# Row sums of two of the four chunks of attention heads taken from the exponentials, and a new order

**Profile.** The page is one execution under the profiler, slowest core; times in us unless marked ns, Lnnn a source line. Parts: engine busy times, 40 slices in busy tenths (PEclk is TensorE's granted clock), DMA queues, the critical chain, the costliest instruction groups (busy, mean ns, idle before and its releaser), DMA issues.

```text
span 134.8 us, 2512 instructions; the slowest of 8 cores (134.1 to 134.8 us)
## 1 busy us (share of the span) xinstructions
PE 127.8 (95%) x844; PEld 103.9 (77%) x844; DVE 86.6 (64%) x212; ACT 95.9 (71%) x235; POOL 105.4 (78%) x109
## 2 busy tenths in 40 slices
PE   7999899999999999999999999999999999999950
PEld 1765666667888889898899899888999889875740
DVE  0054888576422467777867777788897878727852
ACT  3003897877898899999788887999987544425472
POOL 7000499899999999999999999999999999940000
PEclk9999999999999999999999999999999999999996
DMA  4766999999976864765775774774675200000002
GB/s 128 166 184 169 286 286 204 371 275 316 355 233 187 277 194 158 284 170 175 277 182 187 258 209 151 270 226 134 263 231 165 85 0 0 0 0 5 0 0 78
DMA packets 5682, 24.06 MB, mean 178 GB/s; under 512 B 675, under 2 KB 1955, under 8 KB 3366
## 3 DMA queue, kind: packets, MB, share of 16 engines
q1 hardware_dynamic: 5382, 23.75, 56.8%
q10 hardware_dynamic: 288, 0.15, 0.4%
HBM read 23.64 MB, written 0.26 MB: 177 GB/s over the span
## 4 chain that ended last, share of the span: by engine, by line
PE 84%; DMA 9%; DVE 2%; SPq 1%; ACT 1%; issue 1%; DVEq 0%; ACTq 0%
PE bank L400 58%; PE bank L391 12%; DMA wkv<-in_wkv 9%; PE bank L500 3%; PE bank L755 3%; PE bank L527 2%; PE bank L478 2%; PE bank L415 1%; PE bank L439 1%; PE bank L741 1%; DVE share_of L1042 1%; PE bank L745 1%; PE bank L467 1%; PE bank L759 1%; SPq L289 1%; ACT y_centred L964 1%
## 5 line engine op out<-in xcount | busy, mean ns | idle before, releaser
L362 POOL TENSOR_TENSOR wl<-raw,wh 128x512 fp32r<-128x512 f32 x72 | 90.1, 1310 | 0.5
L772 ACT ACTIVATE wh<-raw 128x512 fp32r<-128x512 f32 x66 | 36.7, 633 | 1.3 <-DMA raw<-in_stream 0.7
L772 ACT ACTIVATE xpth<-bank 128x512 fp32r<-128x512 f32 x16 | 9.6, 599 | 11.7 <-PE bank L391 11.6
L400 PE MATMUL bank<-wh,xtl 128*128 128x512 f32 x40 | 17.1, 427 | 0.0
L400 PE MATMUL bank<-wl,xth 128*128 128x512 f32 x40 | 15.8, 394 | 0.0
L400 PE MATMUL bank<-wh,xth 128*128 128x512 f32 x40 | 15.8, 394 | 0.0
L1135 DVE TENSOR_SCALAR xp<-bank,xsum 128x256 f32<-128x256 f32 x32 | 14.0, 480 | 0.6
L860 ACT ACTIVATE bank<-bank,xmax 128x256 f32<-128x256 f32 x32 | 14.4, 451 | 0.0
L982 DVE TENSOR_TENSOR xptl<-bank,xpth 128x512 fp32r<-128x512 f32 x16 | 11.0, 688 | 3.7 <-ACT xpth L772 3.7
L1126 DVE TENSOR_REDUCE xmax<-bank 128x2 f32<-128x512 f32 x16 | 11.0, 686 | 3.7 <-PE bank L400 3.7
L400 PE MATMUL bank<-wl,xoh 128*128 128x512 f32 x32 | 13.0, 405 | 0.0
(11 more groups left out here) (158 smaller groups left out, 288.1 us busy)
## 6 DMA issues: line engine op xcount, KB each, us to landing
raw<-in_stream SPq DMA_DIRECT2D x17, 1024.0 KB, 6.2
raw<-in_stream SPq DMA_DIRECT2D x4, 512.0 KB, 11.2
wq<-in_wq SPq DMA_DIRECT2D x4, 256.0 KB, 3.9
wo<-in_wo SPq DMA_DIRECT2D x1, 1024.0 KB, 11.3
raw<-in_lora SPq DMA_DIRECT2D x1, 528.0 KB, 4.1
wkv<-in_wkv SPq DMA_DIRECT2D x2, 256.0 KB, 6.2
xt<-in_xt SPq DMA_DIRECT2D x1, 256.0 KB, 3.2
cx_raw<-in_context SPq DMA_DIRECT2D x1, 256.0 KB, 6.3
```

The source lines that it names most:

```text
L362: pool.tensor_tensor(piece(wl, n, j), piece(raw, n, j), piece(wh, n, j).bitcast(F32), ALU.subtract).then_inc(w_split, 1)
L400: mm = pe.matmul(o, l, r, start=(first and i == 0), stop=(last and i == len(ops) - 1), skip_group_check=True)
L772: return act.activation(o, i, ACT.Copy, scale=scale)
```

**Starting point.**

| | before |
|---|---|
| time, median of 3 | 137.4 us (136.31 to 149.12) |
| time of the profiled execution | 136.58 us |
| its span, slowest core | 134.8 us (cores 134.1 to 134.8) |
| mean granted TensorE clock of the cores | 0.990 to 0.994 |
| TensorE busy | 127.8 us (95%) |
| VectorE busy | 86.6 us (64%) |
| ScalarE busy | 95.9 us (71%) |
| GpSimd busy | 105.4 us (78%) |

**Reference program.**

```python
x = layernorm(x + self_attention(x))             # 32 query heads, 8 key heads, head size 16, rotary, causal
x = layernorm(x + cross_attention(x, context))   # 32 heads of 128, 4 key heads
x = layernorm(x + base(x) + lora_of_top_2_experts(x))

# self_attention
scores = einsum('bhqd,bhkd->bhqk', q, k_h) / sqrt(16)
scores = where(causal, finfo.min, scores)
attn = softmax(scores, axis=-1)
ctx = einsum('bhqk,bhkd->bhqd', attn, v_h)
return ctx @ Wo
```

**Patch.** For the second and the fourth chunk (`SUMMED`) the exponentials also write their row sums. VectorE inverts these eight columns, repeats each over 16 columns, TensorE transposes the result into `SUM(c)`, and VectorE (second chunk) or ScalarE (fourth) copies it to SBUF as the factor. The first and third chunk keep their sums as products. Two copies, of the values and of the second half of the queries, go from VectorE to ScalarE, and the copy of the first wave's probabilities goes from ScalarE to VectorE. The order of TensorE's and VectorE's steps is new.

```diff
@@ -229,7 +234,8 @@
 
             return bank[1][:, T:2 * T] if c < 2 else bank[2][:, 0:T] if c == 2 else bank[5][:, 0:T]
 
-        DVE_WAVES = (1, 3, 5)
+        DVE_WAVES = (0, 1, 3, 5)
+        SUMMED = (1, 3)
         ACT_WAVES = [w for w in range(NS) if w not in DVE_WAVES]
 
         def PT_COPIED(w):
@@ -237,6 +243,12 @@
             if w in DVE_WAVES:
                 return pt_copied_dve, DVE_WAVES.index(w) + 1
             return pt_copied, ACT_WAVES.index(w) + 1
+
+        def chunk_read(engine, c):
+
+            if c not in SUMMED:
+                engine.wait_ge(sum_ready, c // 2 + 1)
+            engine.wait_ge(at_ready, c + 1)
 
         def chunked(ap):
             return ap[:, :].rearrange("p (c n) -> p c n", c=C)
@@ -501,7 +513,7 @@
                                        pt[:, w % 4, i, :], start=(e == 0), stop=(e == 1), skip_group_check=True)
                 return mm
 
-            def weigh_values(c):
+            def chunk_free(c):
 
                 for w in (2 * c, 2 * c + 1):
                     pe.wait_ge(*PT_COPIED(w))
@@ -517,8 +529,27 @@
                 if c == C - 1:
 
                     pe.wait_ge(exp_done, NS)
+
+            def sum_rows(c):
+                chunk_free(c)
                 by_quadrant(SUM(c), c, lambda w, o: onepad[:, o:o + QUAD]).then_inc(sum_ready, 1)
+
+            def weigh_values(c):
+                chunk_free(c)
+                if c == 0:
+                    pe.wait_ge(v_copied, 1)
+                if c == 1:
+                    pe.wait_ge(shares_copied_dve, 1)
                 by_quadrant(AT(c), c, lambda w, o: vpad[:, w, o:o + QUAD]).then_inc(at_ready, 1)
+
+            def transpose_shares(c):
+
+                pe.wait_ge(shares_set, SUMMED.index(c) + 1)
+                if c < C - 1:
+                    pe.wait_ge(at_copied, c)
+                else:
+                    pe.wait_ge(exp_done, 6)
+                pe.transpose(SUM(c), shares_of[:, SUMMED.index(c), :], ident[:]).then_inc(shares_ready, 1)
 
             def project_out(c):
                 pe.wait_ge(at_copied, c + 1)
@@ -677,23 +708,27 @@
             project_v()
             transpose_probs(0)
             transpose_q(1)
+            masked((4, 5))
             transpose_probs(1)
-            masked((4, 5))
             scores(1, (0, 1))
             transpose_probs(2)
+            sum_rows(0)
             weigh_values(0)
             transpose_probs(3)
             masked((6, 7))
             scores(1, (2, 3))
             transpose_probs(4)
-            weigh_values(1)
+            transpose_shares(1)
             transpose_probs(5)
             project_out(0)
+            weigh_values(1)
+            weigh_values(2)
+            sum_rows(2)
             transpose_probs(6)
             transpose_probs(7)
-            weigh_values(2)
+            project_out(1)
+            transpose_shares(3)
             weigh_values(3)
-            project_out(1)
             project_out(2)
             project_out(3)
 
@@ -803,8 +838,9 @@
                 if g >= 2:
                     act.wait_ge(pt_ready, g - 1)
                 for i in range(GS):
+                    total = {"accum_out": row_sums[:, g, i:i + 1]} if g // 2 in SUMMED else {}
                     last = act.activation(probs[:, g % 2, i, :], SC[g % len(SC)][:, i * T:(i + 1) * T], ACT.Exp,
-                                          bias=smax[:, g % len(SC), i:i + 1])
+                                          bias=smax[:, g % len(SC), i:i + 1], **total)
                 last.then_inc(exp_done, 1)
 
             def keys_in_blocks():
@@ -819,12 +855,20 @@
                 copy(qt[:, 2 * half:2 * half + 2, :], QTB[half][:, 0:2 * T].rearrange("p (c n) -> p c n", c=2), HD ** -0.5)\
                     .then_inc(qt_copied, 1)
 
+            def values_in_blocks():
+
+                act.wait_ge(v_ready, 1)
+                copy(vpad[:, :, HD:2 * HD], VALB[:, 0:KD].rearrange("p (g d) -> p g d", g=KV)).then_inc(v_copied, 1)
+
             def probs_copy(g):
                 act.wait_ge(pt_ready, g + 1)
                 if g >= 4:
-
-                    act.wait_ge(at_ready, g // 2 - 1)
+                    chunk_read(act, g // 2 - 2)
                 copy(pt[:, g % 4], chunked(PT(g))).then_inc(pt_copied, 1)
+
+            def shares_copied(c):
+                act.wait_ge(shares_ready, SUMMED.index(c) + 1)
+                copy(share_of[:, c % 2, :], SUM(c)).then_inc(shares_copied_act, 1)
 
             def keys_copy(src):
                 act.wait_ge(k_done, src + 1)
@@ -891,7 +935,8 @@
             keys_in_blocks()
             exponentials(0)
             exponentials(1)
-            probs_copy(0)
+            values_in_blocks()
+            queries_scaled(1)
             exponentials(2)
             exponentials(3)
             probs_copy(2)
@@ -902,6 +947,7 @@
             exponentials(7)
             probs_copy(6)
             probs_copy(7)
+            shares_copied(3)
             bring_table(ACT.Sqrt)
             weights_high(2)
             weights_high(2)
@@ -1008,23 +1054,10 @@
                 dve.tensor_tensor(qrot[:, half].rearrange("p (j r n) -> p r j n", j=2, r=NS // 2), r1, r2, ALU.add)\
                     .then_inc(roped_q, 1)
 
-            def values_in_blocks():
-
-                dve.wait_ge(v_ready, 1)
-                dve.tensor_copy(vpad[:, :, HD:2 * HD], VALB[:, 0:KD].rearrange("p (g d) -> p g d", g=KV))\
-                    .then_inc(v_copied, 1)
-
-            def queries_scaled(half):
-
-                dve.wait_ge(qt_ready, half + 1)
-                dve.tensor_scalar(qt[:, 2 * half:2 * half + 2, :], QTB[half][:, 0:2 * T].rearrange("p (c n) -> p c n", c=2),
-                                  HD ** -0.5, None, ALU.mult).then_inc(qt_copied, 1)
-
             def probs_copy(g):
                 dve.wait_ge(pt_ready, g + 1)
                 if g >= 4:
-
-                    dve.wait_ge(at_ready, g // 2 - 1)
+                    chunk_read(dve, g // 2 - 2)
                 dve.tensor_copy(pt[:, g % 4], chunked(PT(g))).then_inc(pt_copied_dve, 1)
 
             def negated_maximum(g):
@@ -1034,12 +1067,27 @@
                 dve.tensor_reduce(smax[:, g % len(SC), :], chunked(SC[g % len(SC)]), AX_X, ALU.max, negate=True)\
                     .then_inc(max_set, 1)
 
+            def shares(c):
+
+                dve.wait_ge(exp_done, 2 * c + 2)
+                k = SUMMED.index(c)
+                link(dve.reciprocal(inverses[:, k, :], row_sums[:, 2 * c:2 * c + 2, :].rearrange("p w i -> p (w i)")))
+                dve.tensor_copy(shares_of[:, k, :].rearrange("p (h d) -> p h d", d=HD),
+                                inverses[:, k, :].unsqueeze(2).to_broadcast([P, 2 * GS, HD])).then_inc(shares_set, 1)
+
+            def shares_copied(c):
+                dve.wait_ge(shares_ready, SUMMED.index(c) + 1)
+                dve.tensor_copy(share_of[:, c % 2, :], SUM(c)).then_inc(shares_copied_dve, 1)
+
             def attn_normalized(c):
-                dve.wait_ge(sum_ready, c + 1)
-                if c < 2:
-
-                    dve.wait_ge(at_ready, c + 1)
-                link(dve.reciprocal(share_of[:, c % 2, :], SUM(c)))
+                if c in SUMMED:
+                    dve.wait_ge(*((shares_copied_dve, 1) if c == SUMMED[0] else (shares_copied_act, 1)))
+                else:
+                    dve.wait_ge(sum_ready, c // 2 + 1)
+                    if c < 2:
+
+                        dve.wait_ge(at_ready, c + 1)
+                    link(dve.reciprocal(share_of[:, c % 2, :], SUM(c)))
                 dve.wait_ge(at_ready, c + 1)
                 dve.tensor_tensor(attn_t[:, c, :], AT(c), share_of[:, c % 2, :], ALU.mult).then_inc(at_copied, 1)
 
@@ -1159,20 +1207,22 @@
             negated_maximum(0)
             negated_maximum(1)
             rope_q(1)
-            values_in_blocks()
             negated_maximum(2)
-            queries_scaled(1)
+            probs_copy(0)
             negated_maximum(3)
             probs_copy(1)
             negated_maximum(4)
             negated_maximum(5)
+            shares(1)
             attn_normalized(0)
             probs_copy(3)
             negated_maximum(6)
+            shares_copied(1)
             negated_maximum(7)
+            probs_copy(5)
             attn_normalized(1)
-            probs_copy(5)
             attn_normalized(2)
+            shares(3)
             attn_normalized(3)
             dve.wait_ge(proj_ready, 1)
             layer_norm(0, WO_ACC, x1_ready)
```

More of the change, by code:

```diff
@@ L135, in decoder @@
         attn_t = sbuf("attn_t", [P, C, T], F32, sa)
+        row_sums = sbuf("row_sums", [P, NS, GS], F32, sa)
+        inverses = sbuf("inverses", [P, 2, 2 * GS], F32, sa)
+        shares_of = sbuf("shares_of", [P, 2, T], F32, sa)
         with ExitStack() as early:
@@ L190, in decoder @@
         sum_ready, at_ready = sem("sum_ready"), sem("at_ready")
+        shares_set, shares_ready, shares_copied_dve, shares_copied_act = (
```

(1 more changed line is left out.)

**After the run.** Slower: a run takes 1.2% more time than it did.

The changed kernel takes 138.43 us (median of 7 runs, 137.47 to 153.06) where the kernel before takes 136.71 us on the same chip (7 runs, 136.31 to 149.12). The ratio is 1.012 with a 95% interval of 1.0088 to 1.0153: slower by 1.2%, inside of 2% but clear of the noise. On another chip it was 1.0104 [1.0058, 1.0149]. Ratios and their intervals leave out the executions in which one die ran longer at a lower granted clock, as the one of 153.06 us, where cores 0 to 3 had 0.82.

The account below looks back on a forecast made before the run. TensorE was taken to bound the stage up to the first cross projections, then the layer norm. Its 0.5 to 0.8 us gain would be waited away, leaving a shift within 0.6 us either way: 137.3 us, range 136.0 to 138.8.

Parts of the forecast that it names:

- VectorE loses two reciprocals: On VectorE in the attention stage: two reciprocals fall away, listed among the savings with no time given.
- The projections' end 0.5 to 0.8 us earlier: On TensorE before the layer norm: 0.94 us of sum products go, transposes add about 0.3; projections end 0.5-0.8 us earlier.
- The exponentials grow by 1.6 us, at most 2.4: On ScalarE: each of 16 summing exponentials takes about 0.1 us more, so together 1.6 us, at most 2.4.
- The slower outcome that the prediction held for the strongest: Summing exponentials cost the full 0.15 us more each, copies wait, projections end 1.5 us later: 138.9 us.
- The table load later, the square root later, the gain waited away: ScalarE's table load at 28.3-28.5 us (27.09 before), root at 32.1-32.4 (32.08 before); TensorE's 0.5-0.8 us gain lost waiting.
- TensorE is busy throughout, and the shift reaches the end unchanged: After the layer norm's transposes TensorE never idles, so a shift of 0.6 us less to 0.6 more reaches the end.

**Why the prediction was wrong.**

The prediction was 137.3 us, which was no change against the 137.4 us known then, with a shift between -0.6 and +0.6 us. The kernel became slower by 1.4 to 1.7 us on two chips (ratios 1.0104 and 1.012). That 138.43 us lies in the range is luck in part, as the kernel before takes 136.7 us by more runs; the direction was missed.

**The main cause** inside the span is a copy that the prediction gave no price: VectorE's spreading of the inverted sums from SBUF to SBUF, which waits for whatever GpSimd instruction is under way. It takes 0.23 us when GpSimd is idle and up to 1.31 us when it isn't, 0.61 us in the mean of 16, and when held ends about 0.08 us behind the GpSimd instruction. The same place on each core meets GpSimd at a different moment, so the cores, which agreed within 0.7 us before, differ by 1.7 us, and the slowest counts. Within one execution the stretch from the first exponential to the layer norm's statistics is 16.87 us on the core whose copies took 0.38 and 0.23 us, 17.51 us where they took 1.31 and 0.23, and 17.85 us where they took 1.17 and 0.74. With this one copy made a reduction it took 0.29 us in all 16 places, and five of eight cores needed 16.93 or 16.94 us. The time of that run (0.9966 [0.9917, 1.0015]) proves less than it seems to, as its granted clock was 0.987 against 0.973 for the kernel before on the same chip, by an estimate worth 0.7%. With the copy kept and the late square root cured instead, at a clock of 0.979, the kernel stayed slower, 1.0094 [1.0048, 1.014].

Two further costs add to it: the layer norm part, 0.38 us on every core, and blocks of instructions fetched behind the end, 0.4 us on one chip and 0.8 us on the other. There they weigh no less than the held copies, which cost the slowest core 0.64 us.

**"VectorE loses two reciprocals."** True, 0.96 us each, but it was taken as relief alone. What came in their place, a small reciprocal of 0.2 us and the copy, stands in VectorE's fixed order ahead of the first chunk's normalisation, the copy of a wave's probabilities and two maxima. On core 7 a copy that took 1.31 us put the reciprocal behind it at 21.05 us and everything on VectorE behind that later. The second such copy stands right ahead of the last chunk's normalisation, and its hold reaches the statistics in full: 0.25 to 0.40 us of it gave 0.25 to 0.41 us on three cores.

**"The projections' end 0.5 to 0.8 us earlier."** Counted from the first exponential it is 0.3 us earlier on the best core, 0.2 us later in the mean and 0.7 us later on the worst. The products saved are real: with the held copy gone, the stage to the statistics is 16.93 us on five of eight cores against 17.13 to 17.15 on most cores before. So the gain is 0.2 to 0.3 us, and the term was too large even without the collision.

**"The exponentials grow by 1.6 us, at most 2.4."** The sums cost about 1.3 us, 0.08 each. Taking them away altogether left the stage at 16.87 to 18.14 us, so this price isn't what ends the stage. The slower outcome that the prediction held for the strongest, summing at the full 0.15 us each and projections 1.5 us later for it, didn't come about.

**"The table load later, the square root later, the gain waited away."** The order of events was right, and the path was not read to its end. The terms for the table load add up to 28.2 us and not to the stated 28.3 to 28.5, a small slip. It came 0.6 to 3.0 us later by core (27.68 to 29.33 us where it was 26.37 to 27.09), and the root 1.29 us behind the statistics instead of 0.95. The next stage didn't only eat the gain, it lost a further 0.38 us on every core (4.01 us instead of 3.63). With the last share copy on VectorE both went back, to 0.95 and 3.60 us. But with the root as late and no row sums the part took 3.62 us. TensorE's own products of the context last until 3.25 us behind the statistics, which leaves some slack that the prediction didn't count; the loss came because VectorE also goes on 0.51 us behind the root's end instead of 0.11. So the root's lateness is needed for the loss and isn't enough for it.

**"TensorE is busy throughout, and the shift reaches the end unchanged."** Right for the span: 100.06 us from there to the end before, 100.05 after. It left out that the time isn't the span. The time stood 1.81 us above the slowest core's span in the runs of the kernel before and 2.18 us above it after the change (2.6 us on the first chip), as a block of instructions is fetched behind the last one. With 18 idle instructions put on ScalarE of the kernel before, all 8 cores fetched such a block and the distance grew to 2.05 us. The rest comes from a second block, TensorE's, which some cores fetch there: without row sums the slowest core fetched this block alone, and the time stood 3.1 us above its span.

The account on the second of the two chips, in medians: 136.67 + 1.0 (slowest core's span, 134.9 to 135.9) + 0.4 (behind it, 1.81 to 2.18) = 138.07 us. In the mean of the profiled cores the 0.55 us of the stage are 0.38 in the layer norm part and 0.17 in the attention. The latter is the sum of the gain of 0.3 us, seen on the core whose copies were short, and of about 0.5 us by which the copies were held.

Open are what VectorE waits for in the 0.40 us behind the root, what makes some cores and not others fetch TensorE's block behind the end, stops of TensorE of up to 1.5 us on single cores that come without any held copy, and whether the reduction and the share copy on VectorE together make the change faster than the kernel before: the stage is 0.2 us shorter on most cores, but the only ratio to be had is 1.0016 [0.9971, 1.0061].

**What to carry to other kernels.**

A small copy between SBUF tiles on VectorE beside a busy GpSimd costs up to one whole GpSimd instruction, and differently on each core; price it at that instruction's length (1.27 us here), not at its own, or use a form that wasn't held here, as a reduction at 0.29 us. When an idle engine's order gets a new step, look at what stands behind the step. And when a change alters the number of instructions of an engine, compare the time minus the slowest span before and after, and look for code transfers behind the store: a part of a difference can lie there. Compare the granted clocks of two sets of runs before comparing their times: 0.014 of it was worth about 1 us here, by an estimate from the cores of one profile (102.7 us at 0.963 to 0.968 and 100.1 us at 1.000 for the same work).

**What the runs showed of the hardware.**

- The same VectorE copy of 128x128 float32 took 0.23 to 1.31 us, and in the run without sums up to 1.23 us, and when held ended 0.08 to 0.09 us behind a GpSimd instruction; a reduction of the same data with a GpSimd cast under way took 0.29 us.
- Eight summing exponentials of 128x128 take 2.83 us against 2.17 us for plain ones, 0.35 against 0.27 us each, with a read of the accumulator of 0.20 to 0.26 us that mostly overlaps the next one.
- With 1738 instructions on TensorE and 319 on ScalarE blocks of code were fetched about 3 us behind the start of the output's transfer; with 1791 and 301 none were. With 343 on ScalarE its block came about 18.6 us ahead of it. On the slowest core ScalarE's block (8 KB) left the time 2.1 to 2.4 us above the span and TensorE's (16 KB) 3.0 to 3.2 us, against 1.8 us with none.
- Twenty instructions on TensorE that only wait on a semaphore already reached moved TensorE's next matmul from 3.43 to 4.41 us, which makes padding a costly way to shift a program.
